# Moving VectorE work in a two-stream attention and mixture-of-experts kernel: rows normalised before keys are split, queries split behind the first maxima, the next pair's norm inside the last attention

## The edit

On VectorE the key split (`split_keys`) moves behind the normalisation of the rows (`turned`) in L0, L1, L2b and L3. The query split moves from before the first maxima to behind them in every attention (`begin` goes; `attend` splits). In phases A and C the next pair's first norm, in C with its `combine`, is made in the last attention of the pair before, between the maxima of (1, 0) and (1, 2) (`come`); GpSimd's root follows it there. In A and L2a the rows are turned ahead of the tail's rows on TensorE, ScalarE and VectorE. The order of the steps is computed from the same costs as before.

```diff
@@ tensor, phase A (phase C, L2a: the same swap)
                     yield "kv", 0.9, 2.0
+                    turn_normed(k)
                     if tail is not None:
                         tail_turn(tail)
-                    turn_normed(k)
                     yield "turns", 0.5, 0.6
...
@@ gpsimd
-                def units(tail=None, coming=None, rooted=False):
+                def units(tail=None, coming=None, rooted=False, next_norm=False):
                     for n in range(STEPS):
...
+                        if next_norm and n == 2:
+                            root()
...
                 for i in range(PAIRS):
                     yield "load"
-                    root()
+                    if i == 0:
+                        root()
                     yield "kv"
                     yield "turns"
-                    yield from attention(i - 1 if i else None)
+                    yield from attention(i - 1 if i else None, next_norm=i + 1 < PAIRS)
...
@@ vector
-                def attend(k, tail=None):
+                def next_of(phase, i):
+                    return (phase, i + 1) if i + 1 < PAIRS else None
+
+                def come(pair):
+
+                    phase, i = pair
+                    if phase == "A":
+                        if w.new(f"x_rest{s}", 16):
+                            dve.wait_ge(sem[f"x_rest{s}"], 16)
+                    else:
+                        combine(i, back[s], f"gathered{s}")
+                    norm(rows_of(i))
+
+                def attend(k, tail=None, coming=None):
...
                     maxima(0, 0)
+                    split(qm, qf).then_inc(sem[f"split_ready{s}"], 1)
                     yield "unit"
                     maxima(0, 2)
                     if tail is not None:
                         gates_in(tail)
                     yield "unit"
                     maxima(1, 0)
+                    if coming is not None:
+                        come(coming)
                     yield "unit"
                     maxima(1, 2)
...
-                def begin():
-                    split(qm, qf).then_inc(sem[f"split_ready{s}"], 1)
-
...
                     taken(*k, "q")
                     if rot:
                         rotate(qf)
                         nc.vector.tensor_copy(qb[s][:], qf[s][:]).then_inc(sem[f"queries_ready{s}"], 1)
-                    begin()
                     yield "q"
-                    yield from attend(k, tail)
+                    yield from attend(k, tail, coming)
...
@@ vector, phase A
-                    if i == 1:
-                        dve.wait_ge(sem[f"x_rest{s}"], 16)
-                    norm(x)
+                    if i == 0:
+                        norm(x)
                     yield "load"
                     k = (s, i, "L0")
                     values(k, "L0v")
+                    yield "kv"
+                    turned(x)
+                    if tail is not None:
+                        tail_turned(tail)
                     taken(*k, "k")
                     split_keys()
-                    yield "kv"
-                    if tail is not None:
-                        tail_turned(tail)
-                    turned(x)
                     yield "turns"
-                    yield from attention(k, x, "L0o", tail=tail)
+                    yield from attention(k, x, "L0o", tail=tail, coming=next_of("A", i))
...
@@ vector, phase B
                     values(k, "L1v")
-                    taken(*k, "k")
-                    split_keys()
...
                     if tail is not None:
                         tail_turned(tail)
                     turned(x)
+                    taken(*k, "k")
+                    split_keys()
                     yield "turns"
...
@@ vector, phase C
-                    combine(i, back[s], f"gathered{s}")
-                    norm(x)
+                    if i == 0:
+                        combine(i, back[s], f"gathered{s}")
+                        norm(x)
+                    turned(x)
                     if tail is not None:
                         tail_turned(tail)
-                    turned(x)
                     yield "turns"
                     values(k, "L2v1")
                     taken(*k, "q")
                     split_keys()
-                    begin()
                     yield "q"
...
                     values(k, "L2v2")
+                    yield "kv"
+                    turned(hh, gain=row("g1"), shift=row("be1"))
                     taken(*k, "k")
                     split_keys()
-                    yield "kv"
-                    turned(hh, gain=row("g1"), shift=row("be1"))
                     yield "turn"
                     taken(*k, "q")
-                    begin()
                     yield "q"
...
                     values(k, "L3v")
                     taken(*k, "k")
                     rotate(kf)
-                    split_keys()
                     yield "kv"
                     turned(x)
+                    split_keys()
                     yield "turn"
-                    yield from attention(k, x, "L3o", True)
+                    yield from attention(k, x, "L3o", True, coming=next_of("C", i))
```

More of the change, by code:

```diff
@@ L955, in units, with attention @@
                         yield "unit"
-                def attention(tail=None, coming=None):
+                def attention(tail=None, coming=None, next_norm=False):
                     yield "q"
-                    yield from units(tail, coming)
+                    yield from units(tail, coming, next_norm=next_norm)
                     yield "att"
@@ L1038, in stream @@
                     yield "turn"
-                    yield from attention()
+                    yield from attention(next_norm=i + 1 < PAIRS)
                 yield from end()
@@ L1226, in stream @@
                     yield "kv"
+                    evacuate(hT[s][:], *k, "hT")
                     if tail is not None:
                         evacuate(attT[s][:], *tail, "tT")
-                    evacuate(hT[s][:], *k, "hT")
                     yield "turns"
@@ L1555, in attend, with attention @@
                     divide(1)
-                def begin():
-                    split(qm, qf).then_inc(sem[f"split_ready{s}"], 1)
                 def split_keys():
                     split(km, kf).then_inc(sem[f"keys_ready{s}"], 1)
-                def attention(k, x, bias, rot=False, tail=None):
+                def attention(k, x, bias, rot=False, tail=None, coming=None):
                     taken(*k, "q")
```

## The computation

```python
def _L0_xattn_ref(q, k, v, ...):               # 16 heads of width 8
    qh = _split_heads(q @ Wq.T + bq)
    kh = _split_heads(k @ Wk.T + bk)
    vh = _split_heads(v @ Wv.T + bv)
    scores = einsum('bhqd,bhkd->bhqk', qh, kh) / sqrt(DK)
    scores = where(causal, scores, -inf)       # L1: no mask; L3: window of 64 and rotary positions
    attn = softmax(scores, axis=-1)
    ctx = einsum('bhqk,bhkd->bhqd', attn, vh)
    return merged @ Wo.T + bo

def _L0_ffn_ref(x, gate_w, w1, w2):            # two experts of eight for each token
    top_v, top_i = top_k(einsum('bsd,ed->bse', x, gate_w), 2)
    gates = softmax(top_v, axis=-1)
    ...

def _L2_xattn_ref(x, encoder_output, ...):
    x = _layernorm(sa + x, g1, be1)            # sa: causal self-attention, "L2a" in the kernel
    x = _layernorm(x + ca, g2, be2)            # ca: cross-attention, "L2b"
    x = _layernorm(x + ffn, g3, be3)
```

## The kernel as it stood

| | |
|---|---|
| time, median of 3 runs | 3807.44 us (3804.05 to 3823.59) |
| the profiled execution, its own time | 3820.63 us |
| its span in the profile | 3818.7 us |
| mean granted TensorE clock | 0.853 |
| busy: TensorE, its weight loads | 2878.4 us (75%), 2120.4 us (56%) |
| busy: VectorE, ScalarE, GpSimd | 2028.2 us (53%), 1361.3 us (36%), 639.8 us (17%) |
| from 1500 to 3300 us (phase C), per 300 us | TensorE busy 245 to 248 us, VectorE 179 to 183 us |

### Profiler output for the unedited kernel

How to read it: one execution, slowest core, us unless ns; L and a number is a source line. 1 busy time by engine, 2 the same in 40 slices (tenths; PEclk the granted TensorE clock), 3 DMA queues, 4 the chain that set the end, 5 groups by cost and what they waited for, 6 DMA issues and landing times. The chain is left out here.

```text
span 3818.7 us, 62592 instructions
## 1 busy us (share of the span) xinstructions
PE 2878.4 (75%) x23570; PEld 2120.4 (56%) x23570; DVE 2028.2 (53%) x6834; ACT 1361.3 (36%) x3026; POOL 639.8 (17%) x853
## 2 busy tenths in 40 slices
PE   5887867665777877878878878878878878959453
PEld 2344646533565755746746746746646646738352
DVE  3566344466444356656656556556656566554411
ACT  1333323232554733323323324324334333327210
POOL 1122111233211011111111111111111111110303
PEclk8778989876988988978979979979879889879776
DMA  6201535300544500000000000000000000014353
GB/s 231 100 23 49 175 120 173 103 25 23 179 145 146 156 9 7 2 8 7 2 8 7 2 9 5 3 8 5 4 10 2 4 9 2 2 36 128 96 144 102
DMA packets 146506, 216.98 MB, mean 57 GB/s; under 512 B 20376, under 2 KB 99232, under 8 KB 146080
## 3 DMA queue, kind: packets, MB, share of 16 engines
q1 hardware_dynamic: 133920, 187.79, 16.2%
q0 software_dynamic: 12288, 25.19, 2.3%
HBM read 159.82 MB, written 53.08 MB: 56 GB/s over the span
## 5 line engine op out<-in xcount | busy, mean ns | idle before, releaser
L1099 ACT ACTIVATE ex<-bank 128x512 f32<-128x512 f32 x896 | 483.3, 601 | 675.6 <-PE bank L441 453.1
L1531 DVE TENSOR_REDUCE mx<-bank 128x4 bf16<-128x512 f32 x640 | 406.7, 684 | 82.8 <-PE bank L422 44.4
L927 POOL TENSOR_TENSOR rstd<-vare,power 128x2 f32<-128x2 f32 x192 | 138.6, 722 | 1378.9 <-DVE vare L1350 1378.4
L936 POOL DMA_INDIRECT sent<-tail_tok,pos x192 | 192.4, 1002 | 601.2 <-DVE pos L1472 557.9
L368 PE MATMUL bank<-hT,wproj 128*128 128x256 f32 x736 | 275.2, 477 | 12.5 <-ACT hT L1069 12.2
L991 POOL TENSOR_TENSOR oT<-oT 128x128 f32<-128x128 f32 x256 | 118.5, 463 | 952.3 <-DVE oT L1644 952.2
L524 PE MATMUL bank<-qm,expert 128*128 128x128 f32 x1872 | 273.4, 293 | 2.0 <-ACT ex L1099 1.4
L596 PE MATMUL bank<-ev,ex 128*128 128x65 f32 x2048 | 271.4, 277 | 0.0
L596 PEld LDWEIGHTS bank<-ev,ex 128*128 128x128 f32 x2048 | 263.9, 196 | 6.1
L524 PEld LDWEIGHTS bank<-qm,expert 128*128 128x128 f32 x1872 | 252.5, 209 | 6.4 <-issue 6.2
L358 PE MATMUL bank<-ident,h_tok 128*128 128x128 f32 x224 | 69.0, 406 | 233.1 <-DVE h_tok L1361 124.7
(11 more groups left out here) (200 smaller groups left out, 5376.4 us busy)
## 6 DMA issues: line engine op xcount, KB each, us to landing
expert<-in_moe SPq DMA_DIRECT2D x78, 578.0 KB, 4.0
expert<-in_moe SPq DMA_DIRECT2D x78, 512.0 KB, 3.8
expert<-in_moe SPq DMA_DIRECT2D x78, 384.0 KB, 3.3
sent<-zeros SPq DMA_DIRECT2D x8, 2560.0 KB, 8.6
qm<-sent SPq DMA_DIRECT2D x234, 64.0 KB, 3.6
answered<-qm SPq DMA_DIRECT2D x234, 64.0 KB, 3.4
ctxT<-ctx_kept SPq DMA_DIRECT2D x32, 128.0 KB, 2.1
wproj<-in_wproj SPq DMA_DIRECT2D x1, 3328.0 KB
```

Source lines behind the costliest of these rows:

```text
L936: nc.gpsimd.indirect_dma_start(sent[s][:], bass.IndirectOffsetOnAxis(ap=pos[s][:, i, j:j + 1], axis=0), tail_tok[s][:, j // 2, :], None).t ...
L1099: give(nc.scalar.activation(ex[s][:, i], ps[:].rearrange("p (i q) -> p i q", i=4), ACT.Exp, scale=SCALE), *key)
L1531: give(nc.vector.tensor_reduce(mx[s][:, b, HB * i:HB * i + HB], ps[:].rearrange("p (i k) -> p i k", i=HB), AX.X, ALU.max), *k, "s", b, i)
```

## On the chip

The kernel now needs 2.5% less time.

The changed kernel takes 3716.69 us (3713.45 to 3720.97), the kernel before 3808.24 us beside it: a ratio of 0.975, 95% interval 0.9724 to 0.9775, 92 us faster.

A forecast was written before the change was run, and what follows sets the result against it. The prediction took attention to be bound by a relay, TensorE waiting for VectorE's normalised rows. 62 us won before the turns less 22 us exposed around the maxima gave 40 us gained: 3767 us, range 3705 to 3822.

The forecast's parts named there:

- The bound: In attention: a relay, not one engine; TensorE busy 75% of the span, its turns waiting 379.4 us for VectorE's normalised rows.
- What leaves the path: Before the turns: key splits (90 us at most), statistics (16 us) and combine (19 us) leave, 125 us; half, 62 us, won.
- What is exposed: In the maxima chain: 92 us of query splits and 35 us of early norm added, 127 us; a sixth, 22 us, exposed.
- VectorE's 80.1 us of idle time before the query split: Claimed to mostly stay, because the wait for the queries' evacuation remains in the earlier step.
- 62 - 22 = 40 us gained: Final sum for the whole kernel: 62 us won before the turns less 22 us exposed around the maxima, net 40 us.
- The rival: Maxima chain: half of 127 us (63 us) exposed, a quarter of 125 us (31 us) won, 3840 us; slower had chance 0.16.

## Afterwards

### Why the prediction had the direction right and the size too small

The forecast was 3767 us, 40 us faster; 92 us were measured. The main cause of the gain is that VectorE hands the normalised rows to TensorE earlier. With the keys split behind the turns alone the kernel gained 69 us, with the next pair's norm made early alone (and the rows turned ahead of the tail's) 48 us, with both 107 us. The third part, queries split behind the first maxima, takes some of it back.

**The bound.** The prediction took attention for a relay in which TensorE waits for VectorE's rows, 379.4 us in all. Right: these waits fell to 313.8 us, and to 308.3 us with keys and norm changed but the queries left alone. The reason is that an engine works in the order of its program. The longest wait of a round, 5.87 us at a turn of L2b, ended only when VectorE had finished the other stream's gates, then values, key split and rows; without the key split ahead it was 4.82 us. The Trainium skill's page "TensorE: Matmul & The Clock Gate" (section "Architectural detail: the array is 16x 32x32, not 1x 128x128") says that VectorE takes its instructions strictly in order; the trace agrees.

**What leaves the path.** The prediction counted 125 us of VectorE's work out of the stretches before the turns (90 us of key splits, 35 us of norm and combine) and took half, 62 us, as won. With keys and norm changed and the queries left alone, the time in which TensorE ran no matmul fell by 59.2 us (940.3 to 881.1). The sum was near, but in part by luck: half was a guess, and its two parts erred in opposite ways. With the keys alone this time fell by 33.0 us where half was 45 us, with the norm alone by 24.5 us where half was 17 us. All three falls are measured from a profile of before that ran 12 to 16 us longer than the medians of that kernel, so they may be somewhat smaller.

**What is exposed.** A sixth of 127 us was charged for the query splits and the early norm in the chain of maxima; the prediction puts it at 22 us, though a sixth is 21. The query split gave back 12.5 us of it (881.1 to 893.6 us without a matmul) on top of the other two parts, and costs 13 to 44 us of time, depending on which of them is there; the 13 us beside both are at the edge of the noise. The early norm paid although it stands in that chain, 48 us alone. Right in sign, and of that order; why the query split costs more beside one part than beside both stays open. The prediction also expected VectorE's 80.1 us of idle time before the query split to mostly stay. They did not: with the keys moved alone they were 57.8 us, where the key split now stands between the rows and the wait for the queries.

**The step that failed** is the last: "62 - 22 = 40 us gained", which takes time for waits only and leaves TensorE's own work as long as it was. The time without a matmul fell by 46.7 us in the profiled executions, near the 40 us. But the same 23570 matmuls also took 57.3 us less, while the mean granted clock rose from 0.853 to 0.872. That term was missing from the sum, put at nothing without a reason, and it is about half of the 104 us between the two profiles (12 us more than between the medians).

**Why the clock rose.** After a wait of 3.44 us at the turn of L2a the clock was 0.50 for the next 10.2 us and 35 matmuls ran; with the wait cut to 1.39 us it stayed at 1.00 and 73 ran. The test that separates the clock from the order: the kernel before, with none of VectorE's work moved and 288 matmuls whose result is overwritten put into 48 of the waits, went to a clock of 0.879 and was 42 us faster (0.9896, interval 0.988 to 0.9913). The Trainium skill's page "TensorE: Matmul & The Clock Gate" says in the section "HAM oscillation — how this bites in real kernels", that idle gaps between bursts of matmuls send the array back to its slower clock; these runs agree. How much one wait costs is not settled by its length: with the keys moved alone the same turn of L2a waited 3.43 us, yet the 35 matmuls that took 9.40 us before took 7.10 us there (5.10 us after the whole change). How the 57.3 us divide among the waits stays open.

**The rival** in which half of the added work is exposed in the chain of maxima and the kernel becomes slower: only the query split shows such a cost, and it was outweighed. With the early norm and the query split, but the keys split first as before, the kernel stood at 0.9992, so beside the query split the gain did hang on the order of the keys.

### To carry to other kernels

When TensorE waits for another engine many times, a wait that is removed can count more than its length: here the whole change gained 104 us for 46.7 us less without a matmul, and putting the norm back cost 46.4 us for 28.8 us. Price the matmuls behind the wait as well, at the granted clock of that stretch in the profile. In an engine that serves two streams in order, put the instruction that another engine waits for first, and work that is only needed later (here the key split) behind it. A bundle of moves should be timed part by part: one of these three, the query split, lost time beside either of the others, inside a bundle that gained.

### What had not been expected of the hardware

Matmuls whose result is thrown away made the kernel before 42 us faster: 80.4 us of fillers in idle stretches went with 87.6 us less for the other matmuls (up to 16 us of it a surplus in the profile of before). Small shifts in waits were enough to matter: in a round of phase C, 4.4 us less without a matmul went with 5.9 us less of matmul time. And one and the same wait, 3.44 and 3.43 us, was followed by the same 35 matmuls in 9.40 us at a clock of 0.50 in one kernel and in 7.10 us at 0.76 in another, so a wait's length alone did not tell its cost.
